# A DLRM tower in fp32 on one core: weights and table splits put into other slots of a written-out order

## The chip, the cores and the metric

The kernel runs on one core of one Trainium2 chip. The metric is the device time of one execution in microseconds (us); lower is better. The chip's engines each work through a queue of their own: TensorE (PE, with its weight loads as PEld), VectorE (DVE), ScalarE (ACT), GpSimd (POOL) and SyncE (SP), and they meet only through semaphores.

## The reference

Twenty-six tables are looked up by 2048 rows of ids, and each sample's 27 vectors of 128 numbers (a dense one and 26 looked up) are multiplied with one another. The 351 products above the diagonal, with the dense vector in front of and behind them, go through three layers:

```python
e = jnp.stack([tbl_0[ids[:, 0]], ..., tbl_25[ids[:, 25]]], axis=1)
all_vecs = jnp.concatenate([dense_proj[:, None, :], e], axis=1)      # (2048, 27, 128)
interactions = jnp.einsum('bnd,bmd->bnm', all_vecs, all_vecs)
z = jnp.concatenate([dense_proj, interactions[:, rows, cols]], axis=1)
h = jnp.concatenate([z, dense_proj], axis=1)                          # (2048, 607)
h = jnp.maximum(h @ W_top1 + b_top1, 0.0)                             # 512
h = jnp.maximum(h @ W_top2 + b_top2, 0.0)                             # 256
y = h @ W_top3
```

All arrays are fp32.

## The kernel before

The batch is cut into 16 tiles of 128 samples (`T` = 0 to 15), and two tiles make a chunk `c` of 256 samples. `t` is the tile's place in its chunk.

**Hot tables.** Ten small tables (1000 or 1250 rows; in the first chunk seven of them) are not gathered. They stand in SBUF, 125 rows deep, and a row is picked by multiplying the table with a one-hot matrix that DVE makes by comparing ids with row numbers (`onehot_piece`, L736). A piece is three or four blocks of a table for 256 samples; four pieces have buffers (`OH = 4`), so DVE in slot s makes the piece that TensorE takes three pieces later. In the first chunk the product is made in plain fp32 from `tab_raw` (L427). From the second on it is made in fp32r with the table split in two (`tab_hi`, `tab_lo`, L434), so each table has to be split before: ScalarE rounds it into `tab_hi` (L668) and copies a part into PSUM `ps_m` (L673), and DVE subtracts (L808, L812) into `tab_lo`. `hot_hi(q)` and `hot_lo(q)` are these two halves; `LOAD_AT`, `HI_AT` and `LO_AT` say in which (tile, slot) table q is loaded and split.

**Cold tables.** GpSimd gathers the other tables' rows by an indirect DMA each (L409), in batches of four. TensorE turns a batch (`turn`, L445, four transposes into `ps_xt`), and ScalarE evacuates it into `X` (L599). ScalarE also evacuates each hot table (`hot_evac`, L589) into `X`. `xt_at(T)` says at which slots the batches of a tile are turned.

**Gram and z.** When X of a tile is complete, four steps of 32 x 32 little products (`gram`, L462) run in the slots 1 to 4 of the next tile, each after ScalarE's evacuation of the step before it (`gram_evac`, L606). The result G is stored to DRAM and read back transposed as `z_raw`, which ScalarE and DVE split into `z_hi` and `z_lo`.

**MLP.** The layers run in three fp32r products (`three_passes`, L467 to L469) for a chunk, one chunk later. The first one, `("h1", 0)` of chunk 0, stands in tile 3, slot 6. It waits for `w_ready`, that is for all six items of the weights to be loaded (`load_w`, by ScalarE's DMA queue) and split: `w_item` is a cast on ScalarE (L664) into `w1_hi` or `w2_hi` and a subtraction on DVE (L799). Item 0 is first the sum of two halves (`add_dense_weights`, L789), made in the buffer of `h2`.

**The order.** Nothing is scheduled by a program. Each tile is a period of 13 slots (the first of 14), and every engine's queue is written out slot by slot over the same tables of numbers; within a slot each engine has a fixed order of its own. SP's queue brings the ids of the hot tables (`ids_b`), stores G and waits for it at slot 5, and then reads z.

Of the kernel before, what the change touches and what calls it, by code (L numbers as in the profile page):

```python
# [59 lines left out]
def pieces_of(T):  # L60

    c, t = divmod(T, TILES)
    if T == 0:
        return dict(enumerate(p for p in PIECES if p[0] == 0))
    mine = [p for p in PIECES if p[0] == c + t]
    return dict(enumerate(mine[:SLOTS - FIRST], FIRST)) if t else dict(enumerate(mine[SLOTS - FIRST:]))


def slots(T):
    return max(SLOTS, len(pieces_of(T)))  # L70
# [37 lines left out]
W_ITEMS = 6  # L108
# [1 line left out]


LOAD_AT = {(0, 2): 5, (0, 4): 6, (1, 1): 7, (1, 4): 8, (1, 7): 9}
HI_AT = {(0, 5): 0, (0, 7): 1, (0, 9): 2, (0, 11): 3, (0, 13): 4, (1, 2): 5, (1, 5): 6, (1, 8): 7, (1, 11): 8, (2, 2): 9}
LO_AT = {(0, 6): 0, (0, 8): 1, (0, 10): 2, (0, 12): 3, (1, 0): 4, (1, 3): 5, (1, 6): 6, (1, 9): 7, (1, 12): 8, (2, 3): 9}
W_LOAD_AT = {(2, 5): 0, (2, 6): 1, (2, 7): 2, (2, 8): 3, (2, 9): 4, (2, 10): 5}
W_ADD_AT = (2, 12)
W_HI_AT = {(3, s): s for s in range(W_ITEMS)}
W_LO_AT = {(3, s + 1): s for s in range(W_ITEMS)}
HEAD_DENSE_SLOT = 5


# [5 lines left out]
def xt_at(T):  # L127

    n, out = len(batches(T)), {}
    for b in range(n):  # L130
        out.setdefault((b + 1) * slots(T) // n - 1, []).append(b)
    return out


# [19 lines left out]
def dlrm_kernel(nc, idx, ids_rows, dense_t, hot_tables, cold_tables, w1_pairs, w1_dense, w2, b2, w3, out):  # L154
    ctx = ExitStack()
    with ctx:
# [417 lines left out]
        def _(act):  # L574
# [106 lines left out]
            for T in range(NTILE):  # L681
# [3 lines left out]
                for s in range(slots(T)):  # L685
# [10 lines left out]
                    if (T, s) in LOAD_AT:  # L696
                        load_table(act, LOAD_AT[T, s])
                    if (T, s) in HI_AT:
                        hot_hi(HI_AT[T, s])
                    if (T, s) in W_LOAD_AT:  # L700
                        load_w(act, W_LOAD_AT[T, s])
                    if (T, s) in W_HI_AT:
                        w_item(W_HI_AT[T, s])
                    if s == Z_SLOT[t] and T > 1:
# [20 lines left out]
        def _(dve):  # L725
# [96 lines left out]
            for T in range(NTILE):  # L822
# [4 lines left out]
                for s in range(slots(T)):  # L827
# [6 lines left out]
                    if s > 0 and mlp_at(T, s - 1):  # L834
                        mlp_item(*mlp_at(T, s - 1))
                    if (T, s) in LO_AT:
                        hot_lo(LO_AT[T, s])
                    if (T, s) == W_ADD_AT:
                        add_dense_weights()
                    if (T, s) in W_LO_AT:  # L840
                        w_item(W_LO_AT[T, s])
                    if s - 1 == Z_SLOT[t] and T > 1:
# [57 lines left out]
```

## Time and profile before

| | |
|---|---|
| median of 3 runs | 373.0 us (371.46 to 373.89) |
| profiled execution, its own time | 375.38 us |
| its span, first to last instruction | 373.3 us |
| mean granted TensorE clock | 0.977 of full |
| TensorE matmuls busy | 341.0 us, 91% |
| VectorE busy | 245.9 us, 66% |
| ScalarE busy | 172.7 us, 46% |
| GpSimd busy | 249.3 us, 67% |

The profile shows one execution. About 2.1 us of its time lie outside the span, and the whole is 2.4 us above the median. "Busy" counts only instructions that compute; the time an engine stands idle before an instruction is shown with what released it.

### The profile page before, as it was taken

Reading aid. Unit: us, or ns where it says so; the run is one execution under the profiler, and the core shown is the slowest. Engines: PE = TensorE matmul, PEld = TensorE weight load, DVE = VectorE, ACT = ScalarE, POOL = GpSimd, SP = SyncE. Lnnn points to the kernel's source line nnn. Section 1 sums busy time; section 2 is a strip of 40 time slices with the busy share of each in tenths; the row PEclk is TensorE's granted clock in tenths of the full one; section 3 lists DMA queues with packets and bytes.
Section 4 is the critical chain, followed back from the end, with each engine's and each line's share of the span. In section 5 each row is a group of like instructions: output and inputs, shape, how many; then the busy total and the mean of one; then the engine's idle time right before and its main releaser. Section 6 shows DMA issues by size and latency. Waiting matters only on the chain.

```text
span 373.3 us, 14083 instructions
## 1 busy us (share of the span) xinstructions
PE 341.0 (91%) x6283; PEld 320.3 (86%) x6283; DVE 245.9 (66%) x286; ACT 172.7 (46%) x334; POOL 249.3 (67%) x270
## 2 busy tenths in 40 slices
PE   1799698958799999999999989999999999999887
PEld 0688587947799999999999989898999999998786
DVE  3578479986684868676875768576784778551122
ACT  1159586643343643454444534354434534354433
POOL 5777777777776777777776777667776777765000
PEclk9999899996899999999999999999999999999989
DMA  7994389493543535364543635254453635242120
GB/s 186 248 224 103 111 216 197 113 286 113 144 107 95 140 104 133 87 139 102 137 124 100 141 106 132 67 131 109 123 139 92 146 102 137 64 118 93 23 68 1
DMA packets 50365, 46.68 MB, mean 125 GB/s; under 512 B 30641, under 2 KB 42176, under 8 KB 50306
## 3 DMA queue, kind: packets, MB, share of 16 engines
q1 hardware_dynamic: 39118, 21.27, 23.4%
q0 software_dynamic: 8384, 17.19, 18.5%
q10 hardware_dynamic: 2804, 7.34, 7.0%
q8 instruction: 49, 0.80, 0.9%
q14 instruction: 10, 0.08, 0.1%
HBM read 38.68 MB, written 7.09 MB: 123 GB/s over the span
## 4 chain that ended last, share of the span: by engine, by line
PE 84%; DMA 8%; issue 3%; ACT 2%; DVE 2%; POOL 1%
PE ps_hot L434 36%; PE ps_g L462 13%; PE ps_xt L445 8%; PE ps_m L467 6%; PE ps_m L469 6%; PE ps_m L468 6%; PE ps_hot L427 6%; DMA ids_b<-ids_rows 4%; DMA rows<-tbl,idx_sb 2%; DMA z_dram<-G 2%; DVE onehot L736 1%; PE ps_m L504 1%; DMA idx_sb<-idx 1%; POOL rows L409 1%; ACT tab_hi L668 1%
## 5 line engine op out<-in xcount | busy, mean ns | idle before, releaser
L409 POOL DMA_INDIRECT rows<-tbl,idx_sb x262 | 248.5, 948 | 92.3 <-issue 75.5
L736 DVE TENSOR_TENSOR onehot<-ids_b,ps_row 125x1024 fp32r<-125x1024 int32 (+1 forms) x161 | 179.1, 1147 | 25.0 <-PE ps_hot L434 21.6
L434 PE MATMUL ps_hot<-onehot,tab_hi 125*128 125x256 f32 x602 | 106.1, 296 | 2.7 <-DVE onehot L736 2.1
L434 PE MATMUL ps_hot<-onehot,tab_lo 125*128 125x256 f32 x602 | 98.5, 283 | 0.0
L434 PEld LDWEIGHTS ps_hot<-onehot,tab_hi 125*128 125x128 f32 x602 | 83.8, 193 | 4.9 <-DVE onehot L736 2.8
L434 PEld LDWEIGHTS ps_hot<-onehot,tab_lo 125*128 125x128 f32 x602 | 83.9, 192 | 0.0
L599 ACT COPY X<-ps_xt 128x512 f32<-128x512 f32 (+1 forms) x66 | 44.1, 669 | 53.9 <-PE ps_xt L445 52.4
L462 PE MATMUL ps_g<-X 128*27 128x27 f32 x3968 | 54.3, 194 | 11.5 <-ACT X L589 4.5
L462 PEld LDWEIGHTS ps_g<-X 128*27 128x27 f32 x3968 | 44.7, 106 | 23.0 <-issue 5.1
L589 ACT COPY X<-ps_hot 128x256 f32<-128x256 f32 x77 | 53.3, 692 | 8.6 <-PE ps_hot L434 6.1
L606 ACT COPY G<-ps_g 128x216 f32<-128x216 f32 x62 | 21.0, 339 | 68.4 <-PE ps_g L462 66.3
L445 PE MATMUL ps_xt<-ident,rows 128*128 128x128 f32 x262 | 41.4, 281 | 2.1 <-DMA rows<-tbl,idx_sb 2.1
L467 PE MATMUL ps_m<-z_hi,w_hi 128*128 128x256 f32 (+1 forms) x112 | 33.5, 299 | 2.8 <-DVE w_lo L799 1.9
L759 DVE SCALAR_TENSOR_TENSOR h_lo<-ps_m,h_hi 128x256 fp32r<-128x256 f32 x28 | 11.9, 424 | 36.6 <-ACT h_hi L627 36.6
L427 PE MATMUL ps_hot<-onehot_raw,tab_raw 125*128 125x256 f32 x112 | 26.9, 398 | 8.4 <-DVE onehot_raw L736 8.4
L445 PEld LDWEIGHTS ps_xt<-ident,rows 128*128 128x128 f32 x262 | 30.4, 143 | 3.5 <-DMA rows<-tbl,idx_sb 2.5
L468 PE MATMUL ps_m<-z_lo,w_hi 128*128 128x256 f32 (+1 forms) x112 | 32.2, 287 | 0.0
L469 PE MATMUL ps_m<-z_hi,w_lo 128*128 128x256 f32 (+1 forms) x112 | 32.1, 286 | 0.0
L427 PEld LDWEIGHTS ps_hot<-onehot_raw,tab_raw 125*128 125x128 f32 x112 | 22.0, 201 | 11.7 <-issue 8.6
L627 ACT ACTIVATE h_hi<-ps_m 128x256 fp32r<-128x256 f32 x28 | 10.7, 384 | 32.9 <-PE ps_m L469 32.9
L467 PEld LDWEIGHTS ps_m<-z_hi,w_hi 128*128 128x128 f32 (+1 forms) x112 | 21.6, 193 | 3.2 <-DVE w_lo L799 2.1
L736 DVE TENSOR_TENSOR onehot_raw<-ids_b,ps_row 125x1024 f32<-125x1024 int32 x14 | 16.6, 1217 | 10.8 <-PE ps_hot L427 6.1
(69 smaller groups left out, 277.1 us busy)
## 6 DMA issues: line engine op xcount, KB each, us to landing
ids_b<-ids_rows SPq DMA_DIRECT2D x77, 128.0 KB
z_dram<-G SPq DMA_DIRECT2D x16, 432.0 KB, 2.7
rows<-tbl,idx_sb POOLq DMA_INDIRECT x262
tab_raw<-tbl ACTq DMA_DIRECT2D x7, 448.0 KB
z_raw<-z_dram SPq DMA_DIRECT2D x48, 52.0 KB
tab_raw<-tbl ACTq DMA_DIRECT2D x3, 560.0 KB
dense_x<-dense_t SPq DMA_DIRECT2D x8, 128.0 KB
z_raw<-z_dram SPq DMA_DIRECT2D x48, 6.5 KB
```

The costliest lines, as they stand in the source:

```text
L409: pool.indirect_dma_start(rows[:, k % RS, i, :], None, cold_tables[q], bass.IndirectOffsetOnAxis(ap=idx_sb[:, T, q - Q0:q - Q0 + 1], axis= ...
L427: last = nc.tensor.matmul(acc, tab_raw[0:KP, K0[q] + k, :], onehot_raw[0:KP, n % OH, k - k0, :], start=k == 0, stop=k == KT[q] - 1)
L434: last = nc.tensor.matmul(acc, w[0:KP, K0[q] + k, :], onehot[0:KP, n % OH, k - k0, :], start=(k == 0 and w is tab_hi), stop=(k == KT[q] - ...
L445: last = nc.tensor.transpose(ps_xt[:, k % 2, i * P:(i + 1) * P], rows[:, k % RS, i, :], ident[:, :])
L462: last = nc.tensor.matmul(gram_bank(T, h)[NQ * j:NQ * j + NV, i * NV:(i + 1) * NV], one, one, start=True, stop=True)
L467: nc.tensor.matmul(acc, w_hi, x_hi, start=start, stop=False)
L468: nc.tensor.matmul(acc, w_hi, x_lo, start=False, stop=False)
L469: return nc.tensor.matmul(acc, w_lo, x_hi, start=False, stop=stop)
L589: nc.scalar.copy(x_pair(c)[:, :, :, 1 + q], ps_hot[:, TABLE_NO[c, q] % 2, 0:CHUNK].rearrange("p (t s) -> p t s", t=TILES)).then_inc(hot_in ...
L599: nc.scalar.copy(x_tile(T)[:, :, n0:n0 + n], ps_xt[:, k % 2, 0:n * P].rearrange("p (n s) -> p s n", n=n)).then_inc(xt_in_x, 1)
L606: nc.scalar.copy(G[:, :, GG * h:GG * (h + 1)], gram_bank(T, h)[:, 0:GG * NV].rearrange("p (i m) -> p m i", i=GG)).then_inc(gram_in_g, 1)
L736: nc.vector.tensor_tensor(into[0:KP, n % OH, 0:k1 - k0, :], ids_b[0:KP, tn % IDS:tn % IDS + 1, :].broadcast_to([KP, k1 - k0, CHUNK]), ps_r ...
```

## The change

Four tables of numbers and one rule for slots are changed; no instruction is added or taken away. Tables 4 and 5 are split later: the cast of table 4 goes from tile 0, slot 13, to tile 1, slot 1, that of table 5 from slot 2 to slot 3 of tile 1, and DVE's halves follow. The turns of tile 0 go one slot later (2, 5, 8, 11, 13 and not 1, 4, 7, 10, 13). The weights are loaded in slots 0 to 5 of tile 2 and not 5 to 10, and split in slots 6 to 12 of tile 2 and not 0 to 6 of tile 3; the sum for item 0 goes from slot 12 to slot 5 of tile 2.

```diff
-HI_AT = {(0, 5): 0, (0, 7): 1, (0, 9): 2, (0, 11): 3, (0, 13): 4, (1, 2): 5, (1, 5): 6, (1, 8): 7, (1, 11): 8, (2, 2): 9}
-LO_AT = {(0, 6): 0, (0, 8): 1, (0, 10): 2, (0, 12): 3, (1, 0): 4, (1, 3): 5, (1, 6): 6, (1, 9): 7, (1, 12): 8, (2, 3): 9}
-W_LOAD_AT = {(2, 5): 0, (2, 6): 1, (2, 7): 2, (2, 8): 3, (2, 9): 4, (2, 10): 5}
-W_ADD_AT = (2, 12)
-W_HI_AT = {(3, s): s for s in range(W_ITEMS)}
-W_LO_AT = {(3, s + 1): s for s in range(W_ITEMS)}
+HI_AT = {(0, 5): 0, (0, 7): 1, (0, 9): 2, (0, 11): 3, (1, 1): 4, (1, 3): 5, (1, 5): 6, (1, 8): 7, (1, 11): 8, (2, 2): 9}
+LO_AT = {(0, 6): 0, (0, 8): 1, (0, 10): 2, (0, 12): 3, (1, 2): 4, (1, 4): 5, (1, 6): 6, (1, 9): 7, (1, 12): 8, (2, 3): 9}
+W_LOAD_AT = {(2, s): s for s in range(W_ITEMS)}
+W_ADD_AT = (2, 5)
+W_HI_AT = {(2, 6 + s): s for s in range(W_ITEMS)}
+W_LO_AT = {(2, 7 + s): s for s in range(W_ITEMS)}
...
-        out.setdefault((b + 1) * slots(T) // n - 1, []).append(b)
+        s = (b + 1) * slots(T) // n - 1
+        out.setdefault(min(s + 1, slots(T) - 1) if T == 0 else s, []).append(b)
```

Line numbers of the changed kernel are one higher from there on.

TensorE's queue at the very start, before:

```order
L427 MATMUL ps_hot<-onehot_raw,tab_raw 128x256 x8
L445 MATMUL ps_xt<-ident,rows 128x128 x4
L427 MATMUL ps_hot<-onehot_raw,tab_raw 128x256 x12
L445 MATMUL ps_xt<-ident,rows 128x128 x4
L427 MATMUL ps_hot<-onehot_raw,tab_raw 128x256 x12
```

and now:

```order
L428 MATMUL ps_hot<-onehot_raw,tab_raw 128x256 x12
L446 MATMUL ps_xt<-ident,rows 128x128 x4
L428 MATMUL ps_hot<-onehot_raw,tab_raw 128x256 x12
L446 MATMUL ps_xt<-ident,rows 128x128 x4
L428 MATMUL ps_hot<-onehot_raw,tab_raw 128x256 x12
```

Three pieces (12 products) stand ahead of the first turn and not two (8).

ScalarE's queue around the first gram step, from the last turn's evacuation of tile 0 on, before (`X<-ps_hot` is the last hot table's evacuation, `G<-ps_g` a gram step's):

```order
L599 COPY X<-ps_xt 128x128x3
L668 CAST tab_hi<-tab_raw 125x1024
L673 CAST ps_m<-tab_hi 125x1024
L589 COPY X<-ps_hot 128x256
L606 COPY G<-ps_g 128x27x8
L599 COPY X<-ps_xt 128x128x4
L314 DMA tab_raw<-tbl_1 112x1280
L314 DMA tab_raw<-tbl_1 13x1280
L606 COPY G<-ps_g 128x27x8
L668 CAST tab_hi<-tab_raw 125x1024
L673 CAST ps_m<-tab_hi 125x1024
L606 COPY G<-ps_g 128x27x8 x2
```

and now:

```order
L600 COPY X<-ps_xt 128x128x3
L590 COPY X<-ps_hot 128x256
L607 COPY G<-ps_g 128x27x8
L600 COPY X<-ps_xt 128x128x4
L315 DMA tab_raw<-tbl_1 112x1280
L315 DMA tab_raw<-tbl_1 13x1280
L669 CAST tab_hi<-tab_raw 125x1024
L674 CAST ps_m<-tab_hi 125x1024
L607 COPY G<-ps_g 128x27x8 x2
L669 CAST tab_hi<-tab_raw 125x1024
L674 CAST ps_m<-tab_hi 125x1024
L607 COPY G<-ps_g 128x27x8
```

The pair of CAST rows that stood ahead of `X<-ps_hot` now stands between the first and the second G, and the next pair between the third and the fourth.

VectorE's queue in the second half of tile 2 (`h2<-w1_raw` is the sum, `w1_lo` the splits of weights), before:

```order
L736 TENSOR_TENSOR onehot<-ids_b,ps_row 125x1024
L736 TENSOR_TENSOR onehot<-ids_b,ps_row 125x768 x2
L736 TENSOR_TENSOR onehot<-ids_b,ps_row 125x1024
L736 TENSOR_TENSOR onehot<-ids_b,ps_row 125x768
L744 TENSOR_TENSOR z_lo<-z_raw,z_hi 128x3x128
L751 TENSOR_TENSOR z_lo<-X,z_hi 128x128 x2
L736 TENSOR_TENSOR onehot<-ids_b,ps_row 125x768
L736 TENSOR_TENSOR onehot<-ids_b,ps_row 125x1024 x3
L789 TENSOR_TENSOR h2<-w1_raw,h2 128x512
L799 TENSOR_TENSOR w1_lo<-h2,w1_hi 128x512
L799 TENSOR_TENSOR w1_lo<-w1_raw,w1_hi 128x512
L736 TENSOR_TENSOR onehot<-ids_b,ps_row 125x1024
```

and now:

```order
L737 TENSOR_TENSOR onehot<-ids_b,ps_row 125x1024
L737 TENSOR_TENSOR onehot<-ids_b,ps_row 125x768
L790 TENSOR_TENSOR h2<-w1_raw,h2 128x512
L737 TENSOR_TENSOR onehot<-ids_b,ps_row 125x768
L737 TENSOR_TENSOR onehot<-ids_b,ps_row 125x1024
L800 TENSOR_TENSOR w1_lo<-h2,w1_hi 128x512
L737 TENSOR_TENSOR onehot<-ids_b,ps_row 125x768
L800 TENSOR_TENSOR w1_lo<-w1_raw,w1_hi 128x512
L745 TENSOR_TENSOR z_lo<-z_raw,z_hi 128x3x128
L752 TENSOR_TENSOR z_lo<-X,z_hi 128x128 x2
L737 TENSOR_TENSOR onehot<-ids_b,ps_row 125x768
L800 TENSOR_TENSOR w1_lo<-w1_raw,w1_hi 128x512
```

The sum and two splits have moved in ahead of the last 125x768 one-hot, which TensorE takes in the last slot of tile 2; the other four splits stand between the 1024-wide ones behind it.

## Rows read from the trace of the kernel before

**Rows 1.** Page, part 1: busy us, share of the span, instructions

```profile
PE 341.0 (91%) x6283; PEld 320.3 (86%) x6283; DVE 245.9 (66%) x286; ACT 172.7 (46%) x334; POOL 249.3 (67%) x270
```

**Rows 2.** Waits of TensorE, 10 to 100 us: total us, times, longest

```profile
PE ps_g L462 <- ACT X L589: 4.5, 2, 3.2
PE ps_g L462 <- ACT G L606: 2.9, 2, 2.7
PE ps_hot L434 <- DVE onehot L736: 2.1, 2, 1.2
PE ps_xt L445 <- DMA rows<-tbl,idx_sb: 2.1, 1, 2.1
PE ps_m L467 <- DVE w_lo L799: 1.9, 1, 1.9
PE ps_g L462 <- issue: 1.2, 1, 1.2
```

**Rows 3.** Windows: start:end length, PE, PEld, DVE, ACT, POOL busy, PEclk, DMA, GB/s

```profile
42.18:46.10 3.92, 3.92 (x137) 3.48 (x138) 1.81 (x2) 1.69 (x4) 3.01 (x4) 0.56 0.41 107
...
61.12:77.40 16.28, 16.04 (x354) 14.78 (x354) 15.36 (x19) 8.96 (x17) 12.32 (x14) 1.00 0.58 162
...
84.56:90.30 5.74, 4.55 (x128) 4.15 (x132) 3.36 (x5) 1.97 (x4) 4.34 (x5) 0.50 0.40 121
...
96.96:100.90 3.94, 3.94 (x20) 3.94 (x21) 1.50 (x2) 0.95 (x2) 3.02 (x4) 0.57 0.48 102
...
118.00:322.00 204.00, 201.06 (x3854) 192.46 (x3844) 146.68 (x168) 91.95 (x187) 147.68 (x158) 1.00 0.47 118
```

**Rows 4.** Chain that ended last, 0 to 120 us: start, us, what

```profile
8.36 7.41 DMA rows<-tbl,idx_sb
...
16.47 5.18 PE ps_hot L427 x24
...
99.55 0.21 PE ps_m L469
...
103.45 0.12 PE ps_m L467
```

**Rows 5.** Timeline of ScalarE, 38 to 108 us: start, us, instruction, wait

```profile
39.45 1.04 ACT L668 CAST tab_hi<-tab_raw 125x1024 fp32r<-125x1024 f32 x1
40.52 1.02 ACT L673 COPY ps_m<-tab_hi 125x1024 f32<-125x1024 f32 x1
...
43.15 0.34 ACT L606 COPY G<-ps_g 128x216 f32<-128x216 f32 x1 [1.02 <-PE ps_g L462]
44.20 0.67 ACT L599 COPY X<-ps_xt 128x512 f32<-128x512 f32 x1 [0.71 <-PE ps_xt L445]
```

**Rows 6.** Chain that ended last, 45 to 66 us

```profile
47.53 1.15 PE ps_hot L434 x8
48.68 0.70 PE ps_g L462 x51
...
49.77 3.07 DMA z_dram<-G
...
52.85 6.97 DMA ids_b<-ids_rows
```

**Rows 7.** Timeline of TensorE, 76 to 98 us

```profile
78.24 0.62 PE L434 MATMUL ps_hot<-onehot,tab_hi 125*128 125x256 f32 x3 [0.84 <-DVE onehot L736]
```

**Rows 8.** Timeline of ScalarE, 76 to 98 us

```profile
83.66 0.62 ACT L664 CAST w_hi<-h 128x512 fp32r<-128x512 f32 x1 [2.76 <-DVE h L789]
```

**Rows 9.** Groups of VectorE, 61 to 98 us: busy us, mean ns, idle before

```profile
L799 DVE TENSOR_TENSOR w_lo<-w_raw,w_hi 128x512 fp32r<-128x512 f32 x5 | 3.5, 691 | 3.5 <-ACT w_hi L664 3.5
```

**Rows 10.** Timeline of TensorE, 53 to 62 us

```profile
59.41 0.49 PE L445 MATMUL ps_xt<-ident,rows 128*128 128x128 f32 x3
```

**Rows 11.** Timeline of GpSimd's gathers, 46 to 62 us

```profile
50.80 0.95 POOL L409 DMA_INDIRECT rows<-tbl,idx_sb  x1 [0.30 <-issue]
```

**Rows 12.** Timeline of GpSimd's gathers, 58 to 140 us

```profile
84.74 1.14 POOL L409 DMA_INDIRECT rows<-tbl,idx_sb  x1 [0.30 <-issue]
```

## The prediction

> **What bounds the kernel now.** I read the page first: TensorE is busy 91% of the span, no other engine over 67% [rows 1]. The windows come next, to see where the missing 9% lie. From 118 to 322 us TensorE is busy 201.06 of 204.00 us at full clock [rows 3]: that stretch is bound by TensorE's own work, none of it is touched, and whatever is won ahead of it is kept to the end, as long as no feeder runs out. So the case is decided in the first 100 us. There the table of waits names six [rows 2]: twice the gram waits for an evacuation into X (4.5 us in all, one of 3.2), twice it waits for G to be emptied (2.9, one of 2.7), twice a one-hot is late (2.1), the first turn waits for its gathered rows (2.1), the first product of the MLP waits for the last weight's split (1.9), and 1.2 us pass inside a gram step with no releaser shown. Together 14.7 us.
>
> The third view is the granted clock. It is 0.56 in the window behind the 3.2 us wait, 0.50 in the one behind the 2.7 us wait and 0.57 in the one behind the 1.9 us wait [rows 3], which is the lower of its two levels (1.2 of 2.4 GHz) for most or all of each. What that costs shows in a product of the MLP, 0.21 us there and 0.12 us later at full clock [rows 4]. Priced as busy time times the missing share of the clock: 3.92 x 0.44 = 1.7 us, 4.55 x 0.50 = 2.3 us, 3.94 x 0.43 = 1.7 us; 5.7 us in all.
>
> **Part 1, the turns of tile 0 a slot later.** The first turn can't start before its rows have landed (8.36 + 7.41 = 15.77 us [rows 4]), and two pieces are not enough to fill the time until then. A third piece does: three pieces take 5.18 us [rows 4], one 1.73 us, and the wait is 2.1 us [rows 2]. The one-hot for it is one of those made ahead. Gain **1.7 us**; the remaining 0.3 us of wait stay. The later turns only follow the same work in another order, and the evacuation of the fifth stays in slot 13.
>
> **Part 2, table 4's split behind the first gram step.** ScalarE's queue has the cast and the copy, 1.04 + 1.02 us [rows 5], between the last turn's evacuation and that of the last hot table, for which the gram waits. Taken away, the 3.2 us wait shrinks by 2.1 us to about 1.1, and the clock behind it should stay up (the wait for the one-hot of 1.2 us left it at 1.00), 1.7 us more. But the pair is not gone: it now stands between the first and the second evacuation of G. The third gram step waits for the second of these. From the end of step one, ScalarE does G 0.34, the turn's evacuation 0.67 and the pair 2.1 and G again [rows 5], 3.5 us; TensorE meanwhile has a turn of about 0.4, a step of 0.70 and a piece of 1.15 [rows 6], 2.2 us. That makes a new wait of about 1.3 us, and table 5's pair, now between the third and fourth G, holds the store of G back by 2.1 us less what the faster start spares. ScalarE is then the queue that sets the pace of tile 1, with table 6's split next in it. Given back: 1.7 us, between 1.3 (the wait alone) and 2.1 (all of the pair). Parts 1 and 2: 1.7 + 2.1 + 1.7 - 1.7 = **3.8 us**. Tile 2 starts behind a chain that has this shift in it: store of G 3.07 us, then ids 6.97 us [rows 6], then a one-hot. Both move along with the end of the gram.
>
> **A cover that thins.** Gathers are issued by GpSimd at its own pace and don't move with TensorE. The last gather of tile 1 is issued by 50.80 + 0.95 = 51.75 us [rows 11], its turn is at 59.41 us [rows 10]: 7.7 us between them, 3.9 us once TensorE is 3.8 us earlier. The time to land is seen once, from the end of the fourth issue at 9.3 us to 15.77, some 6.5 us with the DMA engines full; they are as full at the end of tile 1, where ids took 6.97 us [rows 6]. Cost between 0 and 6.5 - 3.9 = 2.6 us, of which the late ids hide about 1.4 us (the turn stands ahead of the one-hot's wait); I take **+0.6**, half of the rest. The Trainium skill, "DMA: Bandwidth & Descriptors", section "Anatomy of one DMA — SWDGE (gpsimd) path", gives about 2.0 us plus the bytes at 436 GB/s for a DMA from GpSimd; for 64 KB that would be an estimate of 2.2 us and a cost of nothing. By it the sum is 0.6 us lower; the landing at 15.77 us is three times as long.
>
> **Part 3, the weights' splits in tile 2.** They are seven instructions on DVE (a sum and six subtractions) of 0.69 us [rows 9]. DVE is busy 15.36 of 16.28 us from 61.12 to 77.40 [rows 3], and TensorE already waits 0.84 us for the one-hot of the last slot [rows 7]; so nothing hides what is put ahead of that one-hot. That is the sum and two splits: 3 x 0.69 = **+2.1 us**. The four behind it (2.8 us) stand between one-hots for slots 3 to 5 of tile 3, with two gram steps, a turn and the wait for X in front of them on TensorE: hidden, and if that cover fails they cost up to 2.8. On ScalarE six casts of 0.62 us [rows 8] lie between evacuations; the queue has room (8.96 of 16.28 us busy [rows 3]). The seven DMA issues move to slots 0 to 5, some 0.5 us each; one lands ahead of the third G and may hold a gram step 0.5 us, which TensorE then spends before a one-hot that is late anyway: 0.
>
> **Part 4, what goes in tile 3.** ScalarE's cast of item 0 stood ahead of the first G and waited 2.76 us for DVE's sum, which stood behind a one-hot that waited for ids [rows 8]. Both gone, the gram's wait for G falls from 2.7 to the 0.34 us of the evacuation itself [rows 5]: **-2.4 us**. The wait for the last split goes with all of its **1.9 us**, since the splits end a dozen slots before. Behind both waits the clock should stay up: **-2.3 and -1.7 us**. The unexplained 1.2 us I leave standing in the sum; it goes in the lower bound. Together -8.3 us.
>
> **The sum**, against the profiled execution's own 375.4 us: -3.8 + 0.6 + 2.1 - 8.3 = -9.4 us. The X evacuation at the end of tile 2 comes a split later (ScalarE finishes the casts first), +0.3: **-9.1 us**, 366.3 us for the profiled execution. That execution lies 2.4 us above the median; the stalls named are set by the queues' order and should be in all executions, so I take the same gain from the median: 373.0 - 9.1 = **363.9 us**.
>
> **The port rule.** In a gather that begins during a split of weights GpSimd's issue takes 1.14 us [rows 12] against 0.95 us otherwise [rows 11]: 0.2 us, 1.4 us for seven, all before turns that have 4 us in hand. The Trainium skill, "SBUF — State Buffer", section "Who interferes with whom", says that the port pair shared by VectorE and GpSimd is an exclusive lock; blocked for all of seven such instructions, gathers would come 7 x 0.69 = 4.8 us later, and this change puts them where gathers have least in hand. The row shows far less than the rule at its strongest; the rule's case is a rival below.
>
> **Rivals.**
> - The clock falls all the same. At the end of tile 2 TensorE has the waits of 0.84 + 2.1 us for the one-hot and 1.3 us for X within a few us of each other. If it falls there, the 2.3 us come back: 366.2 us. For it: the three falls each came behind waits of this size in total. Against: 2.1 us of wait at 15 us left the clock up. 25%.
> - DVE sets the pace for longer. All seven instructions cost (4.8 and not 2.1 us), and the clock falls behind it: 363.9 + 2.7 + 2.3 = 368.9 us. For it: DVE has only 0.9 us free in 16. Against: from 82 to 97 us it has the splits' own waits (3.5 us [rows 9]) back. 10%.
> - Gathers late. With landings of 6.5 us throughout, or GpSimd held by the ports as the rule has it, turns of tiles 1 to 3 wait 2 to 3 us in all: 366.5 us. 10%.
> - The change doesn't do what it says: the first MLP product waits for z_lo of tile 1 in place of the weights, or tile 1 gives all of part 2 back. 1.9 + 1.7 or 2.1 + 1.7 us stay, 367.6 us. 5%.
> - Slower than before, by DVE standing at the sum. It is now at slot 5 of tile 2 with the next one-hots queued behind it, and TensorE has three pieces in hand. The sum waits for two DMAs issued about 11 us before it, in a stretch where 1.8 MB of weights meet ids and gathers. Each us beyond that is a us lost. The longest landing in the rows is 7.4 us; the gain is used up only if these take over 20 us. 375 us or more. 2%.
>
> **How the numbers follow.** Forecast 48%. A measurement of this kernel tells about 1% (3.7 us) from no change. The range reaches down to 361.0: the full sum with the 1.2 us gap gone and no late gather is 373.0 - 10.9 = 362.1, and 1 us for the median's own spread. Up it reaches to 368.6, which takes in the clock's case, the late gathers and the one that does less, and the next one nearly. Faster by over 1% (under 369.3 us): 0.89. Within 1%: 0.08. Slower by over 1%: 0.03.
>
> **What the profile after would show.** First turn still at about 15.8 us with three pieces ahead of it. First gram step near 38.3 us in place of 42.18, PEclk 1.0 behind it, and a new wait of 1 to 1.5 us of the third step for G. Store of G near 46 us. A one-hot wait of 2 to 3 us in the last slot of tile 2. No wait of the gram for G above 0.5 us in tile 3, no wait at the first MLP product, and that product near 88 us in place of 97. From 118 us on the same spacing as before. Wrong would be: a wait of DVE at the sum, turns that wait for rows, or half clock between 75 and 90 us.

## The result, and the profile after

The changed kernel takes 370.0 us (median; 368.3 to 371.6), the one before 373.2 us in the runs beside it. The ratio is 0.990, with a 95% interval of 0.9875 to 0.9928. So the change gains 3 to 4 us where 9.1 were forecast, and the time lies above the range: the ratio is in the stretch within 1% of no change, to which the prediction gave 0.08. The profiled execution takes 371.6 us, the slowest of the changed kernel's sixteen, with a span of 369.7 against 373.3 us. Ratios compare the fast executions of both kernels and medians are over all of them, so the two need not agree to the last digit.

The page, part 1 and one line of part 2 (the granted clock in 40 slices of 9.2 us):

```profile
PE 341.3 (92%) x6283; PEld 319.2 (86%) x6283; DVE 245.4 (66%) x286; ACT 172.6 (47%) x334; POOL 250.4 (68%) x270
...
PEclk9999998995999999999999999999999999999999
```

The work is the same [rows 1]. In the clock's line the seventh and the tenth slice (55 to 65 and 83 to 92 us) stand below full; TensorE still starts at 8.6 us, in the first. The waits of TensorE up to 100 us (total, times, longest):

```profile
PE ps_hot L435 <- DVE onehot L737: 3.5, 3, 1.7
PE ps_g L463 <- ACT X L590: 2.5, 2, 1.3
PE ps_g L463 <- ACT G L607: 2.1, 3, 1.4
PE ps_xt L446 <- DMA rows<-tbl,idx_sb: 0.7, 1, 0.7
PE ps_g L463 <- issue: 0.6, 1, 0.6
PE ps_hot L435 <- issue: 0.6, 1, 0.6
PE ps_hot L428 <- issue: 0.4, 1, 0.4
```

Against [rows 2]: the gram's waits for X and G fell from 7.4 to 4.6 us, the wait for `w_lo` is gone, and the waits for a one-hot (line L435) grew from 2.1 to 3.5 us. TensorE's timeline at the places that decide (start, duration, idle before):

```profile
39.26 0.96 PE L463 MATMUL ps_g<-X 128*27 128x27 f32 x64 [1.17 <-ACT X L590]
...
44.09 0.74 PE L463 MATMUL ps_g<-X 128*27 128x27 f32 x64 [1.42 <-ACT G L607]
...
57.61 0.55 PE L446 MATMUL ps_xt<-ident,rows 128*128 128x128 f32 x3 [0.69 <-DMA rows<-tbl,idx_sb]
59.85 0.74 PE L435 MATMUL ps_hot<-onehot,tab_hi 125*128 125x256 f32 x4 [1.69 <-DVE onehot L737]
...
79.98 0.62 PE L435 MATMUL ps_hot<-onehot,tab_hi 125*128 125x256 f32 x3 [1.58 <-DVE onehot L737]
...
82.69 1.11 PE L463 MATMUL ps_g<-X 128*27 128x27 f32 x64 [1.29 <-ACT X L590]
84.23 0.95 PE L463 MATMUL ps_g<-X 128*27 128x27 f32 x60 [0.43 <-ACT G L607]
85.76 0.30 PE L463 MATMUL ps_g<-X 128*27 128x27 f32 x4 [0.58 <-issue]
...
95.14 0.28 PE L468 MATMUL ps_m<-z_hi,w_hi 128*128 128x256 f32 x1
```

Beside the same instructions of the kernel before, the lead grows and is lost again:

| | before | after | lead |
|---|---|---|---|
| last turn of tile 0 starts | 38.50 | 37.59 | 0.9 |
| first gram step in tile 1 | 42.18 | 39.26 | 2.9 |
| fourth gram step in tile 1 | 48.61 | 45.90 | 2.7 |
| last turn of tile 1 | 59.41 | 57.61 | 1.8 |
| one-hot that ids held up | 61.12 | 59.85 | 1.3 |
| second gram step in tile 2 | 65.32 | 65.36 | 0.0 |
| last hot piece of tile 2 | 78.24 | 79.98 | -1.7 |
| second gram step in tile 3 | 84.56 | 84.23 | 0.3 |
| first MLP product | 96.96 | 95.14 | 1.8 |
| the turn behind it | 101.90 | 98.47 | 3.4 |
| span | 373.3 | 369.7 | 3.6 |

**Where the first lead went.** SP's queue after (a gap between two rows in which SP issues nothing is its wait for the DMA above):

```profile
47.78 0.33 SPq L357 DMA_DIRECT2D z_dram<-G  x1
54.21 0.33 SPq L344 DMA_DIRECT2D ids_b<-ids_rows  x1
```

The store of G takes until 54.21, 6.43 us where it took 3.07 [rows 6]. It left 2 us earlier than before, but the ids behind it are issued 1.4 us later. ScalarE's timeline says what it met, the load of table 8 (560 KB at 47.27 and the rest at 47.62):

```profile
47.27 0.32 ACTq L315 DMA_DIRECT2D tab_raw<-tbl  x1
47.43 0.33 ACT L607 COPY G<-ps_g 128x216 f32<-128x216 f32 x1
47.62 0.42 ACTq L315 DMA_DIRECT2D tab_raw<-tbl  x1
```

In the kernel before, the load went out 0.2 us behind the store (ScalarE's timeline there):

```profile
49.98 0.78 ACTq L314 DMA_DIRECT2D tab_raw<-tbl  x2
```

By queue, in the first 1.5 us of the store, before (49.8 to 51.3 us) and after (47.8 to 49.3), with packets, MB and share of the 16 DMA engines (q1 carries SP's DMAs, q10 ScalarE's, q0 the gathers):

```profile
q1 hardware_dynamic: 69, 0.24, 47.5%
q0 software_dynamic: 34, 0.07, 18.8%
...
q10 hardware_dynamic: 22, 0.11, 72.6%
```

Before, half of the store has moved by then. After, nothing of it has: only the load's packets run.

VectorE pays for the late ids twice:

```profile
58.57 2.35 DVE L737 TENSOR_TENSOR onehot<-ids_b,ps_row 125x1024 fp32r<-125x1024 int32 x2 [1.50 <-DMA ids_b<-ids_rows]
62.22 1.22 DVE L737 TENSOR_TENSOR onehot<-ids_b,ps_row 125x1024 fp32r<-125x1024 int32 x1 [1.29 <-DMA ids_b<-ids_rows]
```

**The clock**, in windows (length, busy time of PE, PEld, DVE, ACT, POOL, granted clock, DMA share, GB/s):

```profile
39.26:43.00 3.74, 3.39 (x140) 2.84 (x140) 0.17 (x1) 2.31 (x4) 2.83 (x3) 1.00 0.45 116
...
47.78:54.21 6.43, 5.87 (x50) 5.69 (x49) 6.43 (x6) 6.37 (x9) 4.71 (x5) 1.00 0.92 247
60.50:65.00 4.50, 4.50 (x83) 4.09 (x82) 3.21 (x5) 0.81 (x2) 3.39 (x4) 0.62 0.89 280
81.30:91.70 10.40, 8.10 (x213) 7.28 (x212) 6.78 (x8) 2.91 (x7) 8.11 (x8) 0.51 0.38 97
95.14:99.00 3.86, 3.86 (x35) 3.86 (x34) 3.01 (x5) 0.97 (x2) 2.94 (x4) 1.00 0.41 99
118.00:320.00 202.00, 199.61 (x3799) 190.36 (x3797) 145.32 (x167) 90.78 (x186) 149.14 (x158) 1.00 0.46 118
```

Behind the first gram step it is at full speed now, where it was 0.56 [rows 3]. But it is at its lower level, 1.2 GHz, for most or all of two other stretches: 60.5 to 65 us, behind the waits for rows and for the one-hot (4.50 x 0.38 = 1.7 us lost; from the one-hot that ids held up to the second gram step of tile 2 TensorE takes 5.51 us, where it took 4.20), and 81.3 to 91.7 us (8.10 x 0.49 = 4.0 us lost, where [rows 3] priced 2.3). At the first MLP products it is full, where it was 0.57. From 118 us TensorE is as busy as in [rows 3]: the lead made by then is kept.

### The profile page after: what moved, and what is told of

Same layout as the page of the kernel before. It is cut to its first block, busy times and chain, and to the rows that moved or that the text cites. A ratio compares the mean times of both kernels' runs of the same rounds, so it can differ in the third digit from the quotient of the medians.

```text
span 369.7 us, 14083 instructions
## 1 busy us (share of the span) xinstructions
PE 341.3 (92%) x6283; PEld 319.2 (86%) x6283; DVE 245.4 (66%) x286; ACT 172.6 (47%) x334; POOL 250.4 (68%) x270
## 4 chain that ended last, share of the span: by engine, by line
PE 84%; DMA 4%; DVE 3%; ACT 3%; issue 3%; ACTq 2%; SPq 0%
PE ps_hot L435 37%; PE ps_g L463 13%; PE ps_xt L446 8%; PE ps_hot L428 7%; PE ps_m L468 6%; PE ps_m L469 5%; PE ps_m L470 5%; DMA z_dram<-G 3%; DVE onehot L737 2%; ACTq L315 2%; DMA ids_b<-ids_rows 1%; ACT tab_hi L669 1%; PE ps_m L505 1%; ACT ps_m L674 1%; DMA z_raw<-z_dram 0%
## 5 line engine op out<-in xcount | busy, mean ns | idle before, releaser
L435 PE MATMUL ps_hot<-onehot,tab_hi 125*128 125x256 f32 x602 | 106.6, 297 | 4.4 <-DVE onehot L737 3.5
L435 PE MATMUL ps_hot<-onehot,tab_lo 125*128 125x256 f32 x602 | 99.3, 285 | 0.0
L435 PEld LDWEIGHTS ps_hot<-onehot,tab_hi 125*128 125x128 f32 x602 | 83.9, 193 | 7.0 <-DVE onehot L737 4.8
L435 PEld LDWEIGHTS ps_hot<-onehot,tab_lo 125*128 125x128 f32 x602 | 84.5, 193 | 0.0
L463 PE MATMUL ps_g<-X 128*27 128x27 f32 x3968 | 55.2, 195 | 7.5 <-issue 2.6
```

The costliest lines, as they stand in the source:

```text
L435: last = nc.tensor.matmul(acc, w[0:KP, K0[q] + k, :], onehot[0:KP, n % OH, k - k0, :], start=(k == 0 and w is tab_hi), stop=(k == KT[q] - ...
L463: last = nc.tensor.matmul(gram_bank(T, h)[NQ * j:NQ * j + NV, i * NV:(i + 1) * NV], one, one, start=True, stop=True)
```

## The experiments

Ratios are against the kernel before, measured beside each run, with 95% intervals. The kernel before had a median of 374.7 us beside e1 to e4, 373.9 beside e5 to e8, 373.6 beside e9 to e12 and 375.6 beside e13 to e16.

### The parts of the change alone

**e1_turns**: the kernel before with the rule for slots alone (the last two added lines of the change's diff). **e2_tables**: with the new `HI_AT` and `LO_AT` alone. **e3_weights**: with the four `W_` lines alone.

> Only the turns of tile 0 go a slot later; tables and weights as before. Theory A (what parts 1 and 2 won was lost because the store of G of tile 0 went out behind the load of table 8, so that SP, which waits for the store, brought the next ids late): here ScalarE's queue has no pair of splits ahead of the last G, the store goes out first as before and lands in about 3 us, and the 1 to 1.4 us won at the first turn are still there at the start of tile 2 and at the end: 0.996 to 0.997 of before. Theory B (the DMA engines are full at the end of tile 1 whatever the order, and the ids land when they land): nothing is left at the start of tile 2, ratio 0.999 to 1.001.

> Only the splits of tables 4 and 5 go behind the beginning of the first gram; turns and weights as before. Theory A: the first gram step comes 2 us earlier, the store of G goes out behind the load of table 8, lands in about 6 us in place of 3, ids come as late as before or later: ratio 0.998 to 1.002. Theory B: the same total, but a store of about 3 us and late ids all the same.

> Only the weights' loads and splits move; turns and tables as before. If the whole gain of the change comes from this part, as the trace of the changed kernel reads (3.4 us, all of it behind the last slot of tile 2): 0.990 to 0.992, with half clock still granted at the start of tile 3 and a one-hot wait of about 2 us in the last slot of tile 2. If parts of the gain come from the head: 0.993 to 0.996.

| | median us | ratio | store of G, us | half clock in the profiled execution |
|---|---|---|---|---|
| e1_turns | 374.7 | 0.998 [0.993, 1.002] | 5.9 | 42-46, 63-67, 87-94 |
| e2_tables | 374.6 | 1.000 [0.996, 1.004] | 5.9 | 61-65, 81-92 |
| e3_weights | 371.8 | 0.993 [0.989, 0.997] | 5.5 | 43-47, 63-67, 84-95 |

The moved turns and table splits gain nothing that shows; the weights' part alone has most of what the change gains. In each of the three the store goes out 0.06 to 0.13 us behind table 8's load and takes 5.5 us or more. For e3 that is telling, since it changes nothing ahead of tile 2: its second gram step there stands at 67.79 us, 2.5 us later than in the kernel before (65.32), with half clock from 63 to 67 us in it. So the store's 3.07 us in the profile before hung on 0.2 us of order that another execution need not have. (e15 below, with the same head, had the store 0.2 us ahead again, and 3.1 us.)

### The store and the load beside it

**e4_load8**: the changed kernel with table 8's load a slot later.

```diff
-LOAD_AT = {(0, 2): 5, (0, 4): 6, (1, 1): 7, (1, 4): 8, (1, 7): 9}
+LOAD_AT = {(0, 2): 5, (0, 4): 6, (1, 1): 7, (1, 5): 8, (1, 7): 9}
```

> The changed kernel with one number changed: table 8 is loaded in slot 5 of tile 1, not 4, so that its two DMAs leave behind the store of G. Theory A: the store lands in about 3 us in place of 6.4, the ids behind it leave 3 us earlier, tile 2 starts 2 to 3 us earlier and keeps it: 367 to 368 us, 0.983 to 0.986 of before. Theory B: the ids are late all the same, 370 us, 0.990 to 0.992.

369.1 us, 0.989 [0.984, 0.993]. The edit didn't part the two: the load left at 47.89 us and the store at 47.92, which took 5.6 us. The expectation of 3 us was not put to the test. But this trace shows what the clock did to the head. Its store is almost as slow and its ids leave 0.7 us sooner (53.48 us). The one-hot's wait is 1.18 us, no turn waits for rows, and the clock is full from 55 to 80 us; from that one-hot to the second gram step of tile 2 TensorE takes 4.19 us, as in the kernel before. The last hot piece and the gram of tile 3 come 2.2 us sooner than in the changed kernel, behind the same three waits:

```profile
77.75 0.63 PE L435 MATMUL ps_hot<-onehot,tab_hi 125*128 125x256 f32 x3 [1.58 <-DVE onehot L737]
80.46 1.12 PE L463 MATMUL ps_g<-X 128*27 128x27 f32 x64 [1.29 <-ACT X L590]
82.01 0.97 PE L463 MATMUL ps_g<-X 128*27 128x27 f32 x64 [0.43 <-ACT G L607]
```

The clock falls here too, but it is low for some 3.5 us and not for 10 (0.52 from 80.3 to 83.8 us), the idle time without a releaser is missing, and the first MLP product stands at 89.99 us.

**e5_load8_early** moves the load three slots the other way, behind table 7's.

```diff
-LOAD_AT = {(0, 2): 5, (0, 4): 6, (1, 1): 7, (1, 4): 8, (1, 7): 9}
+LOAD_AT = {(0, 2): 5, (0, 4): 6, (1, 1): 7, (1, 2): 8, (1, 7): 9}
```

> The changed kernel with table 8 loaded in slot 2 of tile 1, not 4: its 560 KB leave some 4 us ahead of the store of G in place of beside it. In all profiles but that of before the load went out 0.03 to 0.5 us ahead of the store and the store took 5.5 to 6.4 us; in the profile of before it went out 0.2 us behind it and the store took 3.1. Theory A (the load beside it makes the store slow, and SP brings no ids meanwhile): store about 3 us, next ids issued near 51 us and not 54.2, first gram step of tile 2 at 60 to 61 us and not 63, 2 to 3 us less than the changed kernel: 0.983 to 0.986 of before. Theory B (the end of tile 1 is full of transfers and something else gets late): store 5 us or more, or ids as late as now, no gain on the changed kernel: 0.989 to 0.992.

368.5 us, 0.989 [0.982, 0.995]. SP's queue:

```profile
49.24 0.33 SPq L357 DMA_DIRECT2D z_dram<-G  x1
52.94 0.33 SPq L344 DMA_DIRECT2D ids_b<-ids_rows  x1
```

The store takes 3.70 us, the ids go out 1.3 us sooner than in the changed kernel although the store left 1.5 us later, and VectorE waits for no ids. Tile 3's first gram step is at 81.70 us in place of 82.69. The 2 to 3 us expected don't show in the median. **e6_ids5** leaves the store as it is and gives the ids a fifth buffer, so that they are needed a table later.

```diff
-IDS = 4
+IDS = 5
```

> The changed kernel with five buffers of ids, not four: each table's ids are asked for one table earlier, so SP's standing at the store holds back only ids that are needed one table (two pieces, some 2.5 us) later. If late ids are what gave parts 1 and 2 back: no or hardly any wait of VectorE for ids at the start of tile 2, first gram step of tile 2 at 60 to 61 us, 2 to 3 us less in all, 0.983 to 0.986 of before. If the ids were late only because the DMA engines are full, the waits stay and so does the time: 0.989 to 0.992.

368.5 us, 0.987 [0.980, 0.993]. The store still takes 6.1 us, but nobody waits for ids: the first gram steps of tiles 2 and 3 stand at 60.30 and 79.31 us (62.98 and 82.69 in the changed kernel), a lead of 2.7 and 3.4 us; at the end of the span 4.1 are left. So the late ids are what took the head's lead, in part through the clock, which is full from 60 to 65 us here. The span of the changed kernel in this comparison is that of its longest execution; by the medians e6 gains 1.5 us and its interval overlaps the changed kernel's. **e10_before_load8** is e5's edit in the kernel before.

> The kernel before with nothing changed but table 8's load, in slot 2 of tile 1 and not 4. In the kernel before the load and the store of G leave within 0.2 us of each other as well. If its usual execution is like the profiled one (store first, 3.1 us), this gives nothing: 0.998 to 1.002. If that was a lucky order and most executions have a slow store, 2 us go: 0.993 to 0.996, and then the changed kernel lost at the store only what the profile of before happened not to show.

373.9 us, 0.999 [0.995, 1.003]: its store took 3.7 us, and there was nothing to win.

### The clock in tile 3

**e7_splits_late**: the changed kernel with the sum and the splits of weights four slots later, so that one split fewer stands ahead of the late one-hot. **e8_both** has e5's edit too.

```diff
-W_ADD_AT = (2, 5)
-W_HI_AT = {(2, 6 + s): s for s in range(W_ITEMS)}
-W_LO_AT = {(2, 7 + s): s for s in range(W_ITEMS)}
+W_ADD_AT = (2, 9)
+W_HI_AT = {(2, 10): 0, (2, 11): 1, (3, 0): 2, (3, 1): 3, (3, 2): 4, (3, 3): 5}
+W_LO_AT = {(2, 11): 0, (2, 12): 1, (3, 1): 2, (3, 2): 3, (3, 3): 4, (3, 4): 5}
```

> The changed kernel with the weights' sum and splits behind the one-hot of the last slot of tile 2: sum in slot 9, splits in slots 11 of tile 2 to 4 of tile 3; loads as in the change. Theory C (the three instructions ahead of that one-hot cost 1.7 us, and the wait that they make lets the clock fall at the start of tile 3, which costs up to 4 us more): one-hot wait of 0.8 us or less, half clock at the start of tile 3 shorter or gone, 2 to 5 us less than the changed kernel: 0.976 to 0.985 of before. Rival (the clock falls by the three short waits around the gram whatever happens on VectorE): only the 1.7 us, 0.985 to 0.987.

> The changed kernel with table 8 loaded in slot 2 of tile 1 and the weights' splits behind the last one-hot, both edits of the two runs before. If the two causes are separate, their gains add: 4 to 7 us less than the changed kernel, 0.971 to 0.980 of before. If tile 2 is bound by VectorE from its start, an earlier start is only waited away there and this equals the late splits alone.

e7: 369.2 us, 0.990 [0.986, 0.994], no gain that shows, where both readings expected 1.7 us or more. The one-hot's wait fell from 1.58 to 0.85 us, and the clock still fell:

```profile
82.40:89.00 6.60, 4.50 (x107) 4.04 (x100) 4.03 (x6) 1.51 (x3) 5.38 (x5) 0.50 0.24 60
```

e8: 367.6 us, 0.987 [0.980, 0.994]; the store takes 3.7 us, tile 3's gram begins at 78.02 us, and the clock is at half from 80 to 86.6 us. It too misses what was expected (0.971 to 0.980). Halving that one wait doesn't keep the clock up. **e9_filler** therefore gives TensorE work in the places where it would wait or has only small products: in the changed kernel 11 products ahead of the hot piece of slot 12 of tile 2, whose one-hot is late, 9 in slot 1 and 3 in slot 2 of tile 3. They go into `ps_m`, and nobody reads them.

```diff
+FILL_AT = {(2, 12): 11, (3, 1): 9, (3, 2): 3}
...
+            def filler(n):
+                pe.wait_ge(hot_lo_ready, NH)
+                for _ in range(n):
+                    nc.tensor.matmul(ps_m[:, 0, 0:CHUNK], tab_hi[0:KP, 0, :],
+                                     tab_hi[0:KP, 0:2, :].rearrange("p k d -> p (k d)"), start=True, stop=True)
...
+                    if (T, s) in FILL_AT:
+                        filler(FILL_AT[T, s])
```

> The changed kernel with products that nobody reads put on TensorE into its three waits around the start of tile 3: 11 ahead of the last piece of tile 2, 9 between the last turn and the first gram step, 3 between the first and the second (each tab_hi by tab_hi into ps_m, which is free there; about 0.12 us each, 1.3, 1.1 and 0.35 us). Nothing else moves and no wait is taken away. Theory C (it is TensorE's standing idle there that lets the clock fall, whatever it waits for): the clock stays up or is low for at most half as long as the 10 us of the changed kernel, and 2 to 5 us of time go, although there is more work: 0.977 to 0.985 of before. Rival (the clock falls for another reason, such as the kind of work around the gram): the low stretch stays, ratio 0.990 to 0.993.

366.6 us, 0.980 [0.976, 0.983], as expected. Its windows:

```profile
78.00:84.50 6.50, 5.89 (x103) 5.43 (x103) 6.50 (x10) 4.36 (x10) 4.97 (x6) 1.00 0.69 151
84.50:93.00 8.50, 8.08 (x236) 7.21 (x235) 6.87 (x8) 3.59 (x8) 6.67 (x7) 1.00 0.36 107
```

All six executions had a mean clock of 0.990 to 0.995 (0.977 to 0.986 in the 16 of the changed kernel). More work on TensorE, and 3 us less time. The late ids are still there (2.1 us of wait at 60.8 us, clock 0.66 from 60 to 65). **e15_before_filler** asks whether the clock alone would have done it: the kernel before with 6, 9 and 20 fillers in those slots and 14 ahead of the first MLP product.

> The kernel before with unread products in the same waits: 6 ahead of the last piece of tile 2, 9 ahead of the first gram step of tile 3, 20 ahead of the second, 14 ahead of the first product of the MLP. If the two falls of the clock there (2.3 and 1.7 us) come from TensorE's standing idle: 3 to 4 us less than before, 0.989 to 0.992, as much as the change itself brought, without moving any split. If the clock there has another cause: 0.998 to 1.002.

373.7 us, 0.996 [0.992, 1.000]. In the profiled execution the clock is full from 76 to 100 us, yet only some 1.6 us were gained, less than expected. There an idle time without a shown releaser, inside a gram step of tile 3, has grown from 1.2 [rows 2] to 2.94 us. Nor did the fillers hold the clock in every execution: the twelve have a mean of 0.977 to 0.991, and the four slowest 0.977 to 0.982. So neither reading came true, and how the rest divides between that gap and the clock isn't shown.

### Put together

**e11_best**: e8's edits, five buffers of ids, and the splits of tables 4 to 7 another slot later. **e12_best_filler**: the same with 9 and 3 fillers in slots 1 and 2 of tile 3.

```diff
-HI_AT = {(0, 5): 0, (0, 7): 1, (0, 9): 2, (0, 11): 3, (1, 1): 4, (1, 3): 5, (1, 5): 6, (1, 8): 7, (1, 11): 8, (2, 2): 9}
-LO_AT = {(0, 6): 0, (0, 8): 1, (0, 10): 2, (0, 12): 3, (1, 2): 4, (1, 4): 5, (1, 6): 6, (1, 9): 7, (1, 12): 8, (2, 3): 9}
+HI_AT = {(0, 5): 0, (0, 7): 1, (0, 9): 2, (0, 11): 3, (1, 2): 4, (1, 4): 5, (1, 6): 6, (1, 9): 7, (1, 11): 8, (2, 2): 9}
+LO_AT = {(0, 6): 0, (0, 8): 1, (0, 10): 2, (0, 12): 3, (1, 3): 4, (1, 5): 5, (1, 7): 6, (1, 10): 7, (1, 12): 8, (2, 3): 9}
```

> All causes treated: changed kernel, table 8 loaded in slot 2 of tile 1, five buffers of ids, the weights' splits behind the last one-hot of tile 2, and the splits of tables 4 to 7 one slot later, so that the pair of table 4 stands behind the second G and not ahead of it. Expected: no wait of the third gram step for G in tile 1 (1.4 us now), store of G near 45 us in place of 47.8 and landed in under 4, first gram step of tile 2 near 59 us in place of 63, 6 to 9 us less than the changed kernel if the clock stays up at tile 3, 5 us if not: 0.967 to 0.979 of before. Rival (tile 1 is bound by ScalarE's total work whatever its order): as the run with both edits, 0.985 to 0.988.

> The kernel of the run before this one with the unread products put in ahead of the first and the second gram step of tile 3 (9 and 3). If idle time there is what costs the clock, another 2 to 3 us less than without them; if the waits left are too short to matter, the same within 0.5 us.

e11: 369.6 us, 0.982 [0.975, 0.988]. The third gram step of tile 1 waits for nothing now, but the profiled execution has an unexplained 1.6 us inside a gram step there, the clock at half behind it, and the store leaves at 47.92 us and not at the 45 expected. A miss. e12: 367.6 us, 0.984 [0.980, 0.989], no better than e11 by the ratio, where 2 to 3 us were expected. No half clock, but its store takes 5.24 us with no load of a table issued beside it (the last at 41.99 us, the next at 51.99). The windows of its first 3 us:

```profile
47.00:48.00 1.00, 1.00 (x11) 1.00 (x10) 1.00 (x2) 1.00 (x3) 0.90 (x1) 1.00 1.07 246
48.00:49.00 1.00, 0.81 (x7) 0.61 (x6) 0.51 (x1) 0.97 (x2) 0.70 (x2) 1.00 1.03 296
49.00:50.00 1.00, 0.34 (x3) 0.35 (x4) 0.31 (x1) 1.00 (x2) 0.69 (x2) 1.00 0.87 293
```

The DMA engines are full all the same. By queue it is not the ids: from 47 to 48 us GpSimd's gathers take 64% of the engines and what is left of ScalarE's loads 43%, with no packet of the store:

```profile
q0 software_dynamic: 59, 0.14, 64.4%
q10 hardware_dynamic: 36, 0.10, 42.9%
```

So a store can meet a load that left 5 us ahead of it too. **e14_filler_ids5** is e9 with `IDS = 5`, **e16_all_filler** has e5's and e7's edits besides (fillers 9 and 4 in tile 3), and **e13_after_again** is the changed kernel beside them.

> The changed kernel as it is, measured beside the three other kernels of this call so that they can be compared on one chip. 0.988 to 0.993 of before.

> The changed kernel with unread products in TensorE's three waits around the start of tile 3 (11, 9 and 3 of them, as in e9) and with five buffers of ids. With the clock out of the way, late ids are what is left of the lost 3.8 us of the head: 2 to 3 us less than with the unread products alone (0.980), 0.971 to 0.975, no wait for ids at the start of tile 2 and hardly any half clock in the whole profile. Rival (VectorE bounds tile 2, so an earlier start of it is waited away): 0.978 to 0.981.

> The changed kernel with table 8 loaded in slot 2 of tile 1, five buffers of ids, the weights' splits behind the last one-hot, and 9 and 4 unread products ahead of the first and second gram step of tile 3. If the three causes are separate, this comes near what the forecast had: 363 to 365 us, 0.967 to 0.973 of before. If it equals e14, the late splits are worth nothing once the clock is up.

| | median us | ratio | clock of its executions |
|---|---|---|---|
| e13_after_again | 369.7 | 0.983 [0.979, 0.988] | 0.977 to 0.986 |
| e14_filler_ids5 | 364.7 | 0.970 [0.965, 0.975] | 0.995 to 1.000 |
| e16_all_filler | 366.3 | 0.974 [0.969, 0.979] | 0.990 to 1.000 |

The kernel before came out slower beside these, so the changed kernel's ratio is lower here at an equal time; the rows compare with one another. The profile of e13 has the same two low stretches as the changed kernel's first one and a store of 6.3 us. e14 is the best version: two edits on the changed kernel, 5.1 us below it. From 60 to 92 us its clock is at the full 2.4 GHz:

```profile
60.00:92.00 32.00, 29.73 (x687) 26.82 (x688) 28.85 (x35) 18.30 (x36) 24.38 (x26) 1.00 0.67 181
```

Its store takes 5.8 us, and nobody waits for the ids. e16, with a store of 3.8 us and the later splits, is no faster (the intervals overlap): with ids a buffer ahead and the clock up, neither a faster store nor late splits gain anything that shows. It misses the 0.967 to 0.973 expected by a little.

## Why the prediction was wrong

The direction was right; the sum of 9.1 us failed at two of its steps, and part 1 was mis-sized besides. e14 treats just the two: with ids in time and the clock held up it takes 364.7 us, 5.1 less than the changed kernel beside it. That this is close to the 363.9 forecast is in part luck. The kernel before took 375.6 us beside it, so the gain is 11 us and not 9.1, and its first MLP product stands at 91.58 us, behind 23 more products, not near 88.

**First failed step, of parts 1 and 2: "Both move along with the end of the gram"**, said of the store of G and of the ids behind it. It took the store's 3.07 us of [rows 6] as fixed. The end of the gram did come sooner, the store left at 47.78 us and not 49.77, and it passed from 0.2 us ahead of table 8's load to 0.5 us behind it. With both in flight it took 6.4 us, and SP stands at it with the ids queued behind. The lead of 2.7 us was 0 at the second gram step of tile 2: 0.9 went at the turn that waited for rows (0.6 forecast), 0.5 at the one-hot behind the late ids, and 1.3 by the half clock behind these two waits. Shown by e5 (load elsewhere: store 3.7 us, no wait for ids), by e6 (store slow, ids not needed: lead kept), and by e1 and e2, which move the gram's end a little and meet the same load. The prediction followed the store on SP's queue [rows 6] and left out ScalarE's own DMA issues around it, which stand in the view of [rows 5]. In the kernel before, the two are so close that one execution shows 3.1 us and another 5.5 (e3); in the changed kernel and its variants with the load in this place or a slot later, all seven profiles show the load ahead and 5.5 to 6.4 us. Late ids don't always bring the half clock: e7, whose head is the changed kernel's, waited 1.03 us for rows and 1.51 for the one-hot, and its clock is full from 60 to 65 us. How often the kernel before falls on the slow side isn't known, so of the lead of 2.7 us the loss is shown in the traces and only roughly in the medians.

**Second failed step, of part 4: "Behind both waits the clock should stay up"**. Of the 2.3 and 1.7 us, the second came (full clock at the MLP). The first did not: at tile 3 the clock fell at 81.3 us, behind the 1.58 us for the one-hot and as the 1.29 us for X began, ahead of where G is waited for. It stayed down for 10 us, 1.7 us dearer than before. This was the rival at 25%, whose "for" was right, and whose price of 2.3 us was too small. Shown by e9 and e14, in which the same queue order with fillers keeps the clock at 0.99 or more in every execution. The argument against it, "2.1 us of wait at 15 us left the clock up", compared one wait with several: no wait over 1.6 us stands ahead of the fall here. How long the clock then stays down is not set by these waits: e4 has the same three, to the hundredth, and is low for 7 us less. The Trainium skill, "TensorE: Matmul & The Clock Gate", section "HAM oscillation — how this bites in real kernels", tells of a clock that falls in a loop with a DMA wait of 3 to 5 us in each turn; no wait here is that long. Its next section, "A second HAM failure mode: psum-queue depth-cycling", has it fall by small idle times between groups of products; the trace and e9 agree with that one.

**The tally.** Up to tile 2 the forecast had -3.8 + 0.6 = -3.2 us and the table above has 0.0. Of these 3.2 us, 1.1 were missing at the fourth gram step of tile 1 (0.8 by part 1), 0.3 more went at the turn, and the late one-hot and the half clock took 0.5 and 1.3. From there to the turn behind the MLP's first products it had 2.1 + 0.3 - 8.3 = -5.9 us and the table has -3.4. The clock has 2.3 not gained and 1.7 lost; 0.6 came back from the unexplained gap (0.58 us, 1.18 before), 0.4 from the one-hot and 0.3 from X, whose wait did not change. That makes 2.7 of the 2.5 us between; 0.2 are spread.

**The single terms.**
- Part 1, 1.7 us: the first turn waits for nothing (16.13 us), but TensorE begins 0.16 us later, and 0.41 us without a releaser pass at 26.28 us; 0.9 us remain at the last turn. Over by half, and e1's ratio of 0.998 shows none of it.
- Part 2: full clock behind the first gram step, and a new wait of the third step of 1.42 us (1.3 forecast). Right. The step itself is at 39.26 us and not at 38.3, by part 1. The store left 2.0 us sooner and not 3.8: the last G waited until 47.43 us for table 5's pair on ScalarE.
- Gathers: one turn waits 0.69 us for its rows; 0.6 forecast. Right.
- Splits ahead of the last one-hot: 1.74 us later, 2.1 forecast. Right.
- G's wait in tile 3: 0.43 us left of 2.72; 0.34 forecast. The wait at the MLP: none. Right. That product stands at 95.14 us and not near 88, by all that failed ahead of it.
- The port rule: the gathers of GpSimd beside the splits in tile 3 took 1.43 us twice:

```profile
82.06 1.02 POOL L410 DMA_INDIRECT rows<-tbl,idx_sb  x1 [0.30 <-issue]
83.38 1.43 POOL L410 DMA_INDIRECT rows<-tbl,idx_sb  x1 [0.30 <-issue]
85.11 1.43 POOL L410 DMA_INDIRECT rows<-tbl,idx_sb  x1 [0.30 <-issue]
86.85 0.94 POOL L410 DMA_INDIRECT rows<-tbl,idx_sb  x1 [0.31 <-issue]
```

That is half a us each over the 0.94 of the last, more than the 1.14 of [rows 12], and still below the split of 0.68 us that a full lock would add; no turn in tiles 2 and 3 waits for rows, so it cost nothing.
- The range took in the clock's case by itself. The ids' case was no rival at all. The miss is 3.2 us up to tile 2 and 2.5 behind it, as in the tally.

**The idle time without a releaser**, which the prediction left standing as unexplained, is a wait for TensorE's own instructions, as far as the traces tell; no run was aimed at it. Its place in tile 3's second gram step moves by just as many products as stand ahead of it as fillers, so it belongs to a place in the queue and not to data. And it ends 2.2 to 2.7 us after a packet of 0.02 MB starts on the DMA queue for instructions, in all 16 traces that have it:

| | fillers ahead | products of the step behind the gap | idle us | from the packet's start to the gap's end |
|---|---|---|---|---|
| before | 0 | 4 | 1.18 | 2.50 |
| after | 0 | 4 | 0.58 | 2.26 |
| e2_tables | 0 | 4 | 3.30 | 2.69 |
| e16_all_filler | 13 | 17 | 1.83 | 2.41 |
| e14_filler_ids5 | 23 | 27 | 1.00 | 2.29 |
| e15_before_filler | 35 | 39 | 2.94 | 2.53 |

The packet of the kernel before, in the view of its DMA queues from 84.1 to 84.3 us:

```profile
q8 instruction: 1, 0.02, 36.1%
```

In the two kernels without the gap, e4 and e12, the packet starts 2.7 us or more ahead of TensorE's coming to that place.

**What stays open.** What sets the start of that packet isn't known. Why e11's store did not come sooner is not settled. The ratios of e5 to e8 differ by less than their intervals, so their order rests on the traces.

## What to carry to other kernels

When a change moves the point at which a DMA is issued, look on every other queue for transfers within a few us of its new place, and price what is queued behind it at the time that it takes when they meet, not at the time in the trace; where the wait behind it can't be moved, one more buffer for what comes next does as well as another placement (e6 and e5). TensorE's granted clock is a term of its own: several waits of around 1 us beside small products can be enough for half clock over many us, so removing one of them may gain nothing. Two dozen products that nobody reads paid for themselves in the changed kernel, and 49 in another order of it gained only some 1.6 us: this has to be measured. Where TensorE idles with no releaser, put a few products ahead: if the gap moves by as many, look at the DMA queue for instructions.

## What the hardware showed

- A store of 432 KB to DRAM took 3.1 us with the table's load issued 0.2 us behind it (the kernel before, e15), 3.3 to 3.8 us with the load 5 to 7 us ahead (e5, e8, e10, e11, e16), and 5.5 to 6.4 us with the load 0.03 to 0.5 us ahead (the changed kernel, e1 to e4, e6, e7, e9, e13, e14): nearly twice the time for 0.3 us of order. e12, above, is the exception. In the first 1.5 us the changed kernel's store has moved nothing. The Trainium skill, "DMA: Bandwidth & Descriptors", section "Issuing engines are not separate DMA queues", says that DMAs of different engines run on the same 16 DMA engines and interleave. The rows agree that they share the engines (0.92 busy during the store after), but for the store's first 1.5 us only the load's packets ran.
- 23 unread products made the kernel some 3 us faster (e9 at 0.980 against the changed kernel's 0.990), by a clock of 1.00 in place of 0.51 over 10 us.
- The length of a low stretch is not fixed: at the start of tile 3 3.5 us (e4), 7 (e7) and 10 (the changed kernel) were seen, the first and the last behind the same waits.
- TensorE's idle time without a releaser ends 2.2 to 2.7 us after the start of a packet on the instruction queue, in 16 of 16 traces that have it in tile 3 (0.24 to 3.3 us).
